# Attention: a row group's two half scores folded into a difference, a Relu and one add-and-max

## The diff under test

In two of the 16 row groups of each half but the first (`COPIED`), so in 14 row groups of a stage, the first unit is no longer the scores of the first 512 keys: TensorE makes in its bank the scores of the first 512 keys and, in a second matmul with negated queries, takes off those of the last 512. ScalarE writes the Relu of that difference to SBUF. VectorE skips this unit; at the row group's second unit it adds the Relu to the second half scores and takes the maximum of the sum, in one instruction. The negated queries are made by GpSimd, for each two halves, ahead of its copies of the values. Two memsets ahead of the loop set the column of maxima that is no longer written.

```diff
@@ -2438,6 +2438,10 @@
 FIRST_PAIRS = FIRST_UNITS // 2
 LOWEST = -3.0e38
 
+
+
+COPIED = (1, 6)
+
 WARM_ROWS, WARM_FIRST, WARM_TURN, WARM_END = {1: 32, 2: 50}, {1: 15, 2: 18}, 3, 10
 AHEAD_UNITS = 14
 TURN_BEHIND = 4
@@ -2514,7 +2518,7 @@
         "st_mm", "exped", "pv_mm", "ot_ready", "o_turned", "normed", "v_copied", "ones_set")
     w_high, = S("w_high")
     pair_mm, pair_read, qk_out1 = S("pair_mm", "pair_read", "qk_out1")
-    negated, = S("negated")
+    negated, copied, minus_there = S("negated", "copied", "minus_there")
     high_pieces = [(name, WL[name][0] + at, BANK) for name in LATER for at in range(0, WL[name][1], BANK)] if layer == 1 else []
     later_in = dict(zip(LATER, S(*(f"next_in_{n}" for n in LATER))))
     stacks = Stacks(m, S, io)
@@ -2531,6 +2535,7 @@
     rec = a.f32(2, TQ, HG)
     above = a.f32(FIRST_PAIRS, 2, HALF)
     minus_k = a.bf16(HG // 2, HALF)
+    minus_q = minus_k.rearrange("p j (q n c) -> p j q n c", q=2, n=len(COPIED))
     assert a.at <= RAW_AT + WL["proj"][0]
     m.o = o_rows
     scale = HD ** -0.5
@@ -2549,6 +2554,13 @@
         h, n = divmod(u - FIRST_UNITS, UNITS)
         two, half, odd = n // 4, n // 2 % 2, n % 2
         return h + 1, (2 * (two // TQ) + odd) * TQ + two % TQ, half
+
+    copied_units = [FIRST_UNITS + h * UNITS + 4 * two + 1 for h in range(NH - 1) for two in COPIED]
+    copy_of = {u: n for n, u in enumerate(copied_units)}
+    fold_of = {u + 2: n for n, u in enumerate(copied_units)}
+
+    def copy_at(n):
+        return above[:, n % FIRST_PAIRS, 0, :]
 
     def last_of(h):
         return FIRST_UNITS + h * UNITS
@@ -2596,6 +2608,10 @@
     RING = (0, 1, 7)
     PV_BANK = 6 * BANK
 
+    def seen(u):
+
+        return u + 1 - len([c for c in copied_units if c <= u])
+
     def ring_bank(x):
         return RING[slot_of[x] % len(RING)] * BANK
 
@@ -2631,12 +2647,32 @@
 
         @block.gpsimd
         def _(pool):
+            def minus_queries(i):
+                s = i % STACKS
+                pool.wait_ge(*stack_in[s].upto(loaded(s, i // STACKS + 1) if i else 16 * LOADS // 2))
+                if i == 0:
+                    pool.wait_ge(*pair_mm.upto(FIRST_PAIRS))
+                else:
+                    pool.wait_ge(*v_copied.upto(i))
+                if i >= 2:
+                    pool.wait_ge(*s_mm.upto(last_of(2 * i - 3)))
+                done = len(COPIED) * max(2 * i - 1, 0)
+                for q in range(2) if i else (1,):
+                    for n, two in enumerate(COPIED):
+                        at = (TQ * q + two % TQ) * P
+                        ins = pool.tensor_scalar(minus_q[HALF_ROWS:HALF_ROWS + SHIFT, i % 2, q, n, :],
+                                                 q_st[HALF_ROWS:HALF_ROWS + SHIFT, s, two // TQ, at:at + P], -1.0, None, ALU.mult)
+                        ins.then_inc(minus_there.sem, 1)
+                        done += 1
+                        pool.wait_ge(*minus_there.upto(done))
+
             pool.wait_ge(*negated.upto(1))
             pool.memset(v_st, 0.0).then_inc(ones_set.sem, 1)
             pool.wait_ge(*ones_set.upto(1))
             pool.memset(v_st[:, :, :, :, HD:HD + 1], 1.0).then_inc(ones_set.sem, 1)
             pool.wait_ge(*ones_set.upto(2))
             for i in range(NG):
+                minus_queries(i)
                 if i == 2:
                     add_output_bias(pool, m, layer)
                 if i == 3:
@@ -2661,7 +2697,10 @@
                 n, bank = slot_of[x], ring_bank(x)
                 if n >= len(RING):
                     what, j = ring[n - len(RING)]
-                    pe.wait_ge(*{"unit": maxed, "turn": max_read, "out": normed}[what].upto(j + 1))
+                    if what == "unit" and j in copy_of:
+                        pe.wait_ge(*copied.upto(copy_of[j] + 1))
+                    else:
+                        pe.wait_ge(*{"unit": maxed, "turn": max_read, "out": normed}[what].upto(seen(j) if what == "unit" else j + 1))
                 if x[0] == "out":
                     turn_outputs(x[1], bank)
                     return
@@ -2681,6 +2720,10 @@
                     pe.wait_ge(*stack_in[0].upto(16 * LOADS // 2))
                 if h and h % 2 == 0 and x[1] == last_of(h - 1):
                     pe.wait_ge(*stack_in[i % STACKS].upto(loaded(i % STACKS, i // STACKS + 1)))
+                if x[1] in copy_of:
+                    pe.wait_ge(*minus_there.upto(copy_of[x[1]] + 1))
+                    differences(h, col, copy_of[x[1]] % len(COPIED), bank).then_inc(s_mm.sem, 1)
+                    return
                 row_scores(h, col, half, bank).then_inc(s_mm.sem, 1)
 
             def row_scores(h, col, half, bank):
@@ -2688,6 +2731,14 @@
                 rows = slice(HALF_ROWS * (j % 2), HALF_ROWS * (j % 2) + SHIFT)
                 return nc.tensor.matmul(m.ps[:, bank:bank + BANK], q_st[rows, s, j // 2, q * P:(q + 1) * P],
                                         k_st[rows, s, j // 2, half * BANK:(half + 1) * BANK], start=True, stop=True)
+
+            def differences(h, col, n, bank):
+                s, j, q = h // 2 % STACKS, col // TQ, TQ * (h % 2) + col % TQ
+                rows = slice(HALF_ROWS, HALF_ROWS + SHIFT)
+                nc.tensor.matmul(m.ps[:, bank:bank + BANK], q_st[rows, s, j // 2, q * P:(q + 1) * P],
+                                 k_st[rows, s, j // 2, 0:BANK], start=True, stop=False)
+                return nc.tensor.matmul(m.ps[:, bank:bank + BANK], minus_q[rows, h // 2 % 2, h % 2, n, :],
+                                        k_st[rows, s, j // 2, BANK:L], start=False, stop=True)
 
             def spread(pair):
 
@@ -2803,7 +2854,15 @@
                 u = x[1]
                 h, col, half = unit_at(u)
                 bank = ring_bank(x)
+                if u in copy_of:
+                    return
                 dve.wait_ge(*s_mm.upto(u + 1))
+                if u in fold_of:
+                    dve.wait_ge(*copied.upto(fold_of[u] + 1))
+                    first_half = copy_at(fold_of[u])
+                    nc.vector.tensor_tensor_reduce(first_half, m.ps[:, bank:bank + BANK], first_half, 1.0, LOWEST, ALU.add, ALU.max,
+                                                   accum_out=maxes[:, h % 2, col, 1:2]).then_inc(maxed.sem, 1)
+                    return
                 if h == 0:
                     dve.wait_ge(*pair_read.upto(u // 2 + 1))
                     more = above[:, u // 2, u % 2, :]
@@ -2818,7 +2877,7 @@
 
             def negate(h):
 
-                dve.wait_ge(*maxed.upto(last_of(h)))
+                dve.wait_ge(*maxed.upto(seen(last_of(h) - 1)))
                 if h >= 2:
                     dve.wait_ge(*max_turned.upto(h - 1))
                 nc.vector.tensor_reduce(neg[:, h % 2, :], maxes[:, h % 2, :, :] if h else maxes[:, 0, :, 0:1], AX.X, ALU.max, negate=True).then_inc(neg_ready.sem, 1)
@@ -2840,6 +2899,10 @@
             for n, x in enumerate(early):
                 if n == FIRST_UNITS:
                     negate(0)
+                    dve.wait_ge(*neg_ready.upto(1))
+                    for two in COPIED:
+                        ch.mark(nc.vector.memset(maxes[:, :, (2 * (two // TQ) + 1) * TQ + two % TQ, 0:1], LOWEST))
+                    ch.settle(dve)
                 tile_max(x)
             for step in range(steps):
                 if step % TB == OUT_STEP + 1 and step > TB:
@@ -2883,6 +2946,12 @@
                     return
                 nc.scalar.activation(max_t[0:HG * TQ, h % 2, :], m.ps[0:HG * TQ, bank:bank + P], ACT.Copy).then_inc(max_read.sem, 1)
 
+            def copy_scores(u):
+                n, bank = copy_of[u], ring_bank(("unit", u))
+                act.wait_ge(*s_mm.upto(u + 1))
+                act.wait_ge(*maxed.upto(seen(copied_units[n - FIRST_PAIRS] + 2) if n >= FIRST_PAIRS else FIRST_UNITS))
+                nc.scalar.activation(copy_at(n), m.ps[:, bank:bank + BANK], ACT.Relu).then_inc(copied.sem, 1)
+
             def high_piece(i):
                 name, at, n = high_pieces[i]
                 act.wait_ge(*later_in[name].upto(16))
@@ -2897,11 +2966,15 @@
             for x in early:
                 if x[0] == "turn":
                     read_maxima(x[1])
+                elif x[1] in copy_of:
+                    copy_scores(x[1])
             for step in range(steps):
                 exps(step)
                 for x in fills_of(step):
                     if x[0] == "turn":
                         read_maxima(x[1])
+                    elif x[0] == "unit" and x[1] in copy_of:
+                        copy_scores(x[1])
                 if step % TB == 0 and step:
                     read_outputs(step // TB - 1)
                 if 0 <= step - TB < len(high_pieces):
...
```

(2 more changed lines are left out.)

## What the kernel has to compute

```python
attn = jnp.einsum('blhd,bmhd->bhlm', q, k) * scale     # 1024 x 1024 scores of a head, scale = 16 ** -0.5
attn = jax.nn.softmax(attn, axis=-1)                   # row maximum taken off, exp, divided by the row sum
out = jnp.einsum('bhlm,bmhd->blhd', attn, v)
```

## Where the time went without the edit

| | before |
|---|---|
| time, median of 3 (lowest to highest) | 924.21 us (923.57 to 927.5) |
| profiled execution, its own time | 928.51 us |
| span of its slowest core (core 2) | 927.0 us |
| spans of the 8 cores | 918.3 to 927.0 us |
| mean granted TensorE clock, die 0 / die 1 | 0.878 / 0.889 |
| TensorE matmuls busy | 683.0 us (74%) |
| VectorE busy | 660.0 us (71%) |
| ScalarE busy | 541.0 us (58%) |
| GpSimd busy | 257.6 us (28%) |

### One profiled run, no edit

The page is one execution under the profiler, slowest core; times in us unless marked ns, Lnnn a source line. Parts: engine busy times, 40 slices in busy tenths (PEclk is TensorE's granted clock), DMA queues, the critical chain, the costliest instruction groups (busy, mean ns, idle before and its releaser), DMA issues. The chain is left out here.

```text
span 927.0 us, 16881 instructions; the slowest of 8 cores (918.3 to 927.0 us)
## 1 busy us (share of the span) xinstructions
PE 683.0 (74%) x5282; PEld 349.5 (38%) x5297; DVE 660.0 (71%) x1373; ACT 541.0 (58%) x687; POOL 257.6 (28%) x246
## 2 busy tenths in 40 slices
PE   1233573145769999999975796899999998565886
PEld 0112332122536433333333384643333334334474
DVE  3676757886685899999617557589999971887632
ACT  5867863126833388777871633337777787254422
POOL 1121336345744004000002643310350000354443
PEclk9997778557979799999996997989999999778897
DMA  8994000021035101000003103410100000021000
GB/s 263 333 316 172 0 1 1 0 89 60 1 99 114 36 2 36 2 2 2 1 2 78 70 2 109 107 43 2 36 2 2 2 2 2 30 118 42 0 1 12
DMA packets 18469, 50.78 MB, mean 55 GB/s; under 512 B 3904, under 2 KB 10957, under 8 KB 15950
## 3 DMA queue, kind: packets, MB, share of 16 engines
q1 hardware_dynamic: 18376, 49.70, 17.2%
q10 hardware_dynamic: 8, 0.00, 0.0%
HBM read 45.16 MB, written 4.47 MB: 54 GB/s over the span
## 5 line engine op out<-in xcount | busy, mean ns | idle before, releaser
L2865 ACT ACTIVATE arena<-ps 128x1024 f32<-128x1024 f32 x256 | 247.6, 1022 | 76.4 <-PE ps L2719 75.9
L2813 DVE TENSOR_REDUCE arena<-ps 128x1 f32<-128x512 f32 x448 | 276.2, 684 | 13.9 <-PE ps L2689 11.9
L2735 PE MATMUL ps<-arena 128*32 128x256 f32 x2048 | 158.6, 390 | 3.4 <-ACT arena L2865 1.5
L2689 PE MATMUL ps<-arena 48*128 48x512 bf16 x480 | 155.2, 392 | 1.9 <-DVE arena L2810 1.6
L2719 PE MATMUL ps<-arena 49*128 49x512 bf16 x512 | 114.7, 381 | 4.8 <-ACT arena L2865 4.1
L2689 PEld LDWEIGHTS ps<-arena 48*128 48x128 bf16 x480 | 41.6, 94 | 121.2 <-issue 117.0
L2018 POOL TENSOR_TENSOR arena<-arena,neghalf 128x4 f32<-128x4 f32 (+1 forms) x12 | 16.9, 1406 | 239.7 <-DVE arena L1984 130.7
L162 ACT ACT_TABLE_LOAD x15 | 19.2, 1283 | 98.0 <-PEq L2205 21.4
L2152 PE MATMUL ps<-arena,w 128*128 128x512 bf16 (+1 forms) x236 | 60.3, 418 | 17.0 <-DVE arena L2144 14.1
L2735 PEld LDWEIGHTS ps<-arena 128*32 128x32 f32 x2048 | 43.4, 108 | 69.6 <-issue 64.2
L2651 POOL COPY arena<-arena 128x64 f32<-128x64 f32 x64 | 11.6, 236 | 168.2 <-PE ps L2735 167.9
(11 more groups left out here) (389 smaller groups left out, 1226.9 us busy)
## 6 DMA issues: line engine op xcount, KB each, us to landing
arena<-in_ada_w SPq DMA_DIRECT2D x6, 1536.0 KB, 23.1
arena<-in_w SPq DMA_DIRECT2D x7, 1024.0 KB, 11.4
arena<-qk SPq DMA_DIRECT2D x72, 64.0 KB, 2.3
qk<-arena SPq DMA_DIRECT2D x16, 256.0 KB, 2.4
arena<-in_cond_w SPq DMA_DIRECT2D x1, 3584.0 KB, 12.7
arena<-in_w SPq DMA_DIRECT2D x3, 768.0 KB, 8.1
arena<-in_w SPq DMA_DIRECT2D x1, 2048.0 KB, 24.8
arena<-in_ada_w SPq DMA_DIRECT2D x1, 1792.0 KB, 9.7
```

Source lines behind the costliest of these rows:

```text
L2689: return nc.tensor.matmul(m.ps[:, bank:bank + BANK], q_st[rows, s, j // 2, q * P:(q + 1) * P], k_st[rows, s, j // 2, half * BANK:(half + 1 ...
L2735: mm = nc.tensor.matmul(m.ps[32 * j:32 * j + 32, PV_BANK + cols.start:PV_BANK + cols.stop], v_st[:, h // 2 % 2, t, j, :], prob[:, step % S ...
L2813: nc.vector.tensor_reduce(maxes[:, h % 2, col, half:half + 1], m.ps[:, bank:bank + BANK], AX.X, ALU.max).then_inc(maxed.sem, 1)
L2865: nc.scalar.activation(prob[:, step % SLOTS, 2 * r:2 * r + 2, :].rearrange("p j n -> p (j n)"), m.ps[:, (2 + 2 * r) * BANK:(4 + 2 * r) * B ...
```

## Expected

Took VectorE, TensorE and ScalarE as nearly equally loaded in both attention loops, VectorE not alone setting the pace. A third of VectorE's gain, about 0.4 us in each of 14 halves, 5.7 us, leaves 918.5 us, range 909 to 928.

## Timing with the edit

New time over old: 1.0094, so slower.

The kernel with the change took 933.38 us (median of 4 runs, 931.13 to 935.27) beside 923.89 us for the kernel before (4 runs, 923.21 to 927.5): a ratio of 1.0094, 95% interval 1.0071 to 1.0118, so slower by close to 1%. The profiled execution took 931.13 us, its slowest core 929.5 us; the cores of before had spans of 918.3 to 927.0 us, those of after 925.6 to 929.5 us.

What follows compares the result with a forecast made beforehand.

Steps and rivals of the forecast that it cites:

- A third of VectorE's gain: Attention loops: about 0.4 us comes through in each of 14 halves, 5.7 us, leaving 918.5 us.
- the sign of the forecast: Whole kernel: faster by over 0.5% chance 0.50, within 0.5% 0.31, slower by over 0.5% 0.19.
- priced at 12 to 19 us: VectorE at 28 folds: 0.43 to 0.68 us given back each, if VectorE alone set the pace.
- TensorE gets two matmuls more in each half, 0.36 us.: TensorE in the attention loops: two added matmuls cost 0.36 us a half, beside eight steps of 20 us at most.
- ScalarE's slack: ScalarE in a half: two Relus of about 0.60 us take 1.2 us of 5 us slack.
- push the next exponential by up to 0.6 us: ScalarE: each Relu stands between two exponentials, awaits a step's last tile and delays the next exponential up to 0.6 us.
- the way to the slower side: At 28 folds TensorE waits for ScalarE, VectorE for the copied half: 0.5 us each beyond savings, ending near 932 us.
- Memsets and negated queries: Small memsets ahead of the loop and negated queries on GpSimd: cost under 1 us.
- its lower bound: VectorE at each fold: two reduces at 0.60 us less 0.77 us for add-and-max and result reading, 0.43 us at least.

## Review

### Why the prediction was wrong

The main cause, outright: in the attention loops VectorE was nearly full but did not set the pace by itself, so relieving it was worth nothing, while the change put a second matmul, a Relu and an add-and-max one behind the other at places where TensorE, ScalarE and VectorE hand work to each other. With 28 maxima fewer on VectorE and nothing added, the two loops, each from its first to its last exponential, took 320.0 us instead of 320.3, and the kernel ran at 1.000 of its time (0.9979 to 1.0021). With the whole change they took 328.0 us. Taken out of it singly, the second matmul gave back 3.4 us, 0.40 us off each Relu 2.1 us, and a plain maximum in place of the add-and-max 1.5 us. Below, a half is one of the eight parts of a stage's loop, and a fold is one changed row group: a Relu on ScalarE and the add-and-max on VectorE that takes it up.

- **A third of VectorE's gain was to come through, 5.7 us.** This step failed, and with it the sign of the forecast. The gain was read from a busy share of 96% and priced at 12 to 19 us. That price was right as a relief: an add-and-max starts 0.62 us ahead of the reduce behind it, so of two reduces at 0.60 us each 0.58 us are saved, 16 us over 28 folds. But the loop passes its scores through three PSUM banks, and TensorE, with 19.7 busy us of 20, brings the next scores no sooner. With VectorE alone relieved, its waits for score matmuls rose from 3.1 to 7.3 us in 125 us of the loop, and the loops got only 0.3 us shorter. A busy share of 96% beside another of 98% does not tell which engine the loop would follow if one got faster.
- **"TensorE gets two matmuls more in each half, 0.36 us."** The size was of the right order in the full change, too high for the matmul by itself. Taking the second matmul out of the changed kernel gave 3.4 us back, 0.24 us in each of 14 halves; adding it to the kernel before cost 1.3 us, 0.09 us in a half. The prediction named this term and then let a gain of VectorE outweigh it.
- **The Relu was to fit in ScalarE's slack, but push the next exponential by up to 0.6 us.** The mechanism is borne out and the slack was misleading. ScalarE was busy 15 us of 20, yet it works in order, and the Relu can't start until the difference, made last in its step, is done. At one traced place it waited 0.74 us; the next exponential started 0.83 us later than before, since its own scores came later too, and key matmuls behind it 0.63 us later. The Relu alone, beside a relieved VectorE, cost 1.7 us; cutting it from 597 to 197 ns inside the change gave 2.1 us back.
- **"0.5 us at each of 28 folds beyond what is saved", the way to the slower side, "near 932 us".** The outcome went this way, and the measured 933.38 us lies near that figure, but the closeness is in part luck. As worded, 28 times 0.5 us on top of 924.2 us gives 938 us; 932 us comes out only with the saving of 5.7 us taken off again, and the runs show no saving. The loops lost 0.30 us at each fold in them (7.7 / 26). Of its two waits the traces show one clearly: key matmuls behind the Relu start later. At the add-and-max VectorE's recorded waits are for TensorE's scores, 4.8 us in 11 places, and none is for the Relu, though a part of the 1.5 us may be that wait. This way had a chance of 0.19.
- **Memsets and negated queries were to cost under 1 us.** Nothing contradicts it. From the first Relu of a stage to its first exponential, the stretch that holds the memsets, the cores took 19.7 to 24.5 us in the first stage and 19.6 to 19.7 us in the second, against 24.8 to 25.8 and 20.0 us (23.1 on one core) before. In the loops the negated queries were ready at least 16 us before their use.

What stays open: why the three additions cost twice as much together (8.0 us over the kernel with VectorE relieved) as added singly to it or to the kernel before (3.8 us). By the starts of the exponentials the excess lies with the matmul and the Relu at the places where turned maxima are handled too, and with the add-and-max at the others, but no run moved the Relu to another place among the exponentials. No run took the negated queries out either; only their timing speaks against them. How the add-and-max's 1.5 us divide between the instruction and its wait for the Relu wasn't measured inside the change. Of the 9.5 us between the kernels' medians 1.8 us are not found in the traced loops and are unexplained.

### What to carry to other kernels

Before work is moved off the engine with the highest busy share, leave that work out once and time it: here, with 28 maxima left out, 17 us of relief were worth 0.3 us. Where two engines are both above 95% busy and pass work through a ring of few buffers, price a change by what it adds to the chain of hand-overs, and not by the sum of each engine's busy time. Look at when the input of added work is ready, and not only at the slack of its engine: here ScalarE had 5 us of slack in 20, and Relus of 0.6 us that waited for the last matmul of a step still cost time, 1.7 us over 26 places when added alone.

### What the runs showed of the hardware

The loop lengths repeat to 0.2 us over eight cores in the profiled executions of before and after, and to 0.4 us in those of the other kernels, far below the scatter of whole kernels (923.21 to 927.5 us for the one before). So differences of half a microsecond in a loop can be read from single profiles, as far as one execution stands for others: each kernel has one profile here.

A Relu out of PSUM took 597 ns for 512 columns and 197 ns for 32, so 400 ns for 480 columns, 0.83 ns a column, and some 170 ns besides. The Trainium skill has in "ScalarE: Activation LUTs", section "What ACT_TABLE_LOAD costs", 186 ns and 0.833 ns per element for an activation with immediate scale and bias, an estimate of 612 and 213 ns; both measured ones are 15 to 16 ns shorter, and the slope agrees.

The add-and-max of 128x512 took 692 ns plus 83 ns for reading its result, but the reduce behind it started with that reading, 0.62 us after the add-and-max had (418.44 to 419.06 us, and the same at all 28), hardly later than behind a plain reduce (0.60 us). Adding the two durations, as the prediction did for its lower bound, overstates it by a quarter (0.77 against 0.62 us).
